# A Mamba, FFN, attention and MoE block on one core: second step sizes ahead of the scan, layer statistics on ScalarE, Silu ahead of the weight casts

## Chip, cores and metric

One core of one Trainium2 chip. The metric is the device time of one execution in microseconds; the median of three runs is given.

## The reference

Two batches of 512 tokens, hidden size 512, float32. Four residual blocks, each `x + layernorm(f(layernorm(x)))` for the first three (the fourth ends in its own layer norm):

```python
# 1: selective scan (D_IN 1024, 16 states)
x, gate = split(h @ W_in.T); x = silu(causal_conv4(x))
ts, B, C = rms(x @ W_x.T)                 # 32, 16, 16 columns
dt = softplus(ts @ W_dt.T + b_dt); A = -exp(A_log)
state = state * exp(dt * A) + (dt * u) * B ; y = sum_n(state * C)
out = ((y + x * D) * silu(gate)) @ W_out.T
# 2: 4-bit GPTQ FFN, 1376 inner columns, group size 128
w = q * scale - (zero + 1) * scale ; out = (silu(x @ Wg) * (x @ Wu)) @ Wd
# 3: attention whose scores are 16 x 16 within each token
# 4: relu^2 FFN plus a routed low-rank path, then layer norm
```

## The kernel before

The scan runs as 128 pairs (16 chunks of 128 channels, 8 pairs each). For each pair ScalarE makes the decays exp(dt A) into PSUM, GpSimd multiplies dt*u with B, VectorE scans over time, and VectorE (87 pairs) or GpSimd (41) multiplies with C; TensorE sums over states and does all other products of this stage in between, in a ring of three PSUM banks. For every chunk but the first, dt and dt*u are stored to DRAM and loaded back spread over the partitions; the first chunk is spread by TensorE. The order of every engine's work is fixed in the program, and side work (layer norms, convolution, gates, output product) is put between the pairs. The FFN behind it works through 11 column tiles for each batch; in the first batch each turn also unpacks 4-bit weights loaded into four staging slots, scales them (VectorE), casts them to a high half (ScalarE) and makes the low half (VectorE), since each product is made of three float16 products.

Of the kernel before, what the change touches and what calls it, by code (L numbers as in the profile page):

```python
# [17 lines left out]
NT = L // P  # L18
# [141 lines left out]
def build(nc, x_in, ident_in, meanmat_in, shift_in, shifts_in, w_in, conv_in, par_in, alog_in, wx_in, wdt_in,  # L160
# [15 lines left out]
    with ExitStack() as ctx:  # L176
# [26 lines left out]
        mask = at("mask", 26.875, [SG])  # L203
        nmr = at("nmr", 26.90625, [NT])
        fnmr = at("fnmr", 26.9375, [NT])
        nmr1 = at("nmr1", 206.25, [NT])
# [186 lines left out]
        out_done = sem("out_done")  # L393
        nmr_ready = sem("nmr_ready")
        fnmr_ready = sem("fnmr_ready")
        on_ready = sem("on_ready")
# [61 lines left out]
        def _(sp_):  # L458
# [141 lines left out]

            wait_taken(sp_, ("out", 1, NT - 1))
            stage(3)
# [420 lines left out]
        def _(dve):  # L1023
# [98 lines left out]
            def normed_ssm(b):  # L1122

                dve.wait_ge(rr_ready, b + 1)
                dve.tensor_tensor(ssmn[0:64, :], ssm[0:64, :], rr[0:64, :], ALU.mult).then_inc(ssmn_ready, 1)

# [109 lines left out]
            dve.tensor_scalar(aneg[:], aneg[:], -1.0, -TINY, ALU.mult, ALU.min).then_inc(a_ready, 1)  # L1236
            inv_std(("ssm", 1), NT)
            norm_tile("ssm", 1, 0, xn)
            norm_tile("ssm", 1, 1, xn)
# [3 lines left out]
            for n, (dst, done) in enumerate([(rep_dt, spread_dt), (rep_du, spread_du)]):  # L1243
                for h in range(2):
                    dve.wait_ge(spread_done, 2 * n + h + 1)
                    dve.tensor_copy(dst[:, 0, 2 * h, :], psum[:, 2 * h, :]).then_inc(done[h], 1)
            dve.wait_ge(z_stored, 64)

            for i in range(NPAIR):
                cc, q = divmod(i, QP)  # L1250
                scan(i)
                if not on_pool(i):
                    times_c(i)
                if cc and q == 1:
                    take_y(cc - 1)
                if i == 1:
                    dt_sum(1)
                if cc + 2 < NCH and q == (6 if cc == DT_LATE else 5):
                    dt_sum(cc + 2)
                if i == pair_of(("tr", "ssm", 1, 0)) + 3:  # L1260
                    norm_tile("ssm", 1, 2, xn)
                    norm_tile("ssm", 1, 3, xn)
                if i == pair_of(("ms", 1)) + 2:
                    normed_ssm(1)
                if i == pair_of(("out", 0, NT - 1)) + 4:
                    for t in range(NT):
                        wait_taken(dve, ("out", 0, t))
                    stats(("out", 0), [obuf[0][:, t, :] for t in range(NT)])
                if i == pair_of(("out", 0, NT - 1)) + 7:
                    inv_std(("out", 0), NT)  # L1270
                    n = LN[("out", 0)]
                    dve.scalar_tensor_tensor(nmr[:], mv[:, n, :, 0], -1.0, rstd[:, n, :], ALU.mult, ALU.mult)\
                        .then_inc(nmr_ready, 1)
                if i == pair_of(("out", 0, NT - 1)) + 14:
                    dve.wait_ge(out_done, NT)
                    stats(("ffn", 0), x_tiles(0))
                if i == pair_of(("out", 0, NT - 1)) + 18:
                    inv_std(("ffn", 0), NT)
                    n = LN[("ffn", 0)]
                    dve.scalar_tensor_tensor(fnmr[:], mv[:, n, :, 0], -1.0, rstd[:, n, :], ALU.mult, ALU.mult)\  # L1280
                        .then_inc(fnmr_ready, 1)
                for t in range(NT):
                    if i == pair_of(("tr", "ffn", 0, t)) + 3:
                        low_turned(0, [t])
# [138 lines left out]
            for i in range(IC):  # L1423
                ffn_times(0, i)
                if i == 0:
                    scaled(2)
                if i + 3 < IC:
                    unpack(i + 3)
                ffn_low(0, i)
                if i + 2 < IC:  # L1430
                    low_weights(i + 2)
                if i + 3 < IC:
                    scaled(i + 3)
                if i == 0:
                    for t in range(NT):
                        wait_taken(dve, ("out", 1, t))
                    stats(("out", 1), [obuf[1][:, t, :] for t in range(NT)])
                if i == 1:
                    inv_std(("out", 1), NT)
                    n = LN[("out", 1)]  # L1440
                    dve.scalar_tensor_tensor(nmr1[:], mv[:, n, :, 0], -1.0, rstd[:, n, :], ALU.mult, ALU.mult)\
                        .then_inc(nmr_ready, 1)
                if i == 5:
                    dve.wait_ge(out_done, NB * NT)
                    stats(("ffn", 1), x_tiles(1))
                if i == 6:
                    inv_std(("ffn", 1), NT)
                    n = LN[("ffn", 1)]
                    dve.scalar_tensor_tensor(fnmr1[:], mv[:, n, :, 0], -1.0, rstd[:, n, :], ALU.mult, ALU.mult)\
                        .then_inc(fnmr_ready, 1)  # L1450
                if i >= TURN_FIRST:
                    low_turned(1, [i - TURN_FIRST])

# [111 lines left out]
        def _(act):  # L1565
# [87 lines left out]
            def inv_rms(b):  # L1653

                item = ("ms", b)
                wait_work(act, item)
                act.activation(rr[0:64, :], bank(item)[0:64, :], ACT.Ln, bias=epst[0:64, 1:2])\
                    .then_inc(taken_sem(item), 1)
                wait_taken(act, item)
                act.activation(rr[0:64, :], rr[0:64, :], ACT.Exp, scale=-0.5).then_inc(rr_ready, 1)  # L1660

# [48 lines left out]
            def take_out(t):  # L1710
                item = ("out", 0, t)
                wait_work(act, item)
                act.copy(obuf[0][:, t, :], bank(item)).then_inc(taken_sem(item), 1)

            def take_partial(t):
                item = ("part", t)
                wait_work(act, item)
                act.copy(obuf[1][:, t, :], bank(item)).then_inc(taken_sem(item), 1)

            def norm_ffn(t):  # L1720
# [73 lines left out]
            sp_log(0)  # L1794
            for n, (dst, done) in enumerate([(rep_dt, spread_dt), (rep_du, spread_du)]):
                for h in range(2):
                    act.wait_ge(spread_done, 2 * n + h + 1)
                    act.copy(dst[:, 0, 2 * h + 1, :], psum[:, 2 * h + 1, :]).then_inc(done[h], 1)
            act.wait_ge(a_ready, 2)
# [17 lines left out]
            for i in range(NPAIR):  # L1817
                cc, q = divmod(i, QP)
                decay(i)
                if i == 1:  # L1820
                    sp_abs(1)
                    sp_exp(1)
                    sp_log(1)
                if i in (1, 2, 3):
# [11 lines left out]
                for t in range(NT):  # L1836
                    if i == pair_of(("tr", "ssm", 1, t)) + 3:
                        take_turned("ssm", 1, t, xT)
                    if i == pair_of(("out", 0, t)) + 4:
                        take_out(t)  # L1840
                    if i == pair_of(("tr", "ffn", 0, t)) - 1:
                        norm_ffn(t)
# [38 lines left out]
                if i in (7, 2 * QP, pair_of(("cv", 1, 3)) + 5, pair_of(("cv", 1, 7)) + 5,  # L1881
                         pair_of(("gate", 1, 3)) + 9, pair_of(("gate", 1, 7)) + 7):
                    act.preload_act_table_set(LOG_EXP)
                if i == pair_of(("out", 0, NT - 1)) + 6:
                    root(("out", 0), NT)
                if i in (pair_of(("out", 0, NT - 1)) + 8, pair_of(("out", 0, NT - 1)) + 9):
                    first = 2 * (i - pair_of(("out", 0, NT - 1)) - 8)
                    for t in range(first, first + 2):
                        norm_out(0, t)
                if i == pair_of(("out", 0, NT - 1)) + 16:  # L1890
                    root(("ffn", 0), NT)

# [57 lines left out]
            for k in range(NB * IC):  # L1950
                b, i = divmod(k, IC)
                if TURN_FIRST < k < IC:
                    high_turned(1, [k - TURN_FIRST - 1])
                if 0 < k < IC - 2:
                    high_weights(k + 2)
                ffn_silu(k)
                ffn_high(k)
                if k == 0:
                    high_weights(2)
                if k + 3 < IC:  # L1960
                    whole(k + 3)
                if k == IC - 1:
                    high_turned(1, [NT - 1])
                    take16(0)
                if b == 1 and i == 4:
                    for t in range(NT):
                        take_turned("att", 0, t, xTa[0])
                if k == 0:
                    act.preload_act_table_set(LOG_EXP)
# [94 lines left out]
        def _(pool):  # L2064
            def dt_times_u(cc):
                b, c = divmod(cc, DC)
                wait_taken(pool, ("dt", cc))
                if cc == 1:
                    pool.wait_ge(spread_done, 4)
                if cc > 1:  # L2070
                    pool.wait_ge(rep_stored, 32 * (cc - 1))
                pool.tensor_tensor(du_t[:], dt_t[:], u[b][:, c, :], ALU.mult).then_inc(dut_ready, 1)
# [41 lines left out]
            for i in range(NPAIR):  # L2114
# [3 lines left out]
                if i + DBS < NPAIR:  # L2118
                    times_b(i + DBS)
                if i == 1:  # L2120
                    dt_times_u(1)
                if cc + 2 < NCH and q == (7 if cc == DT_LATE else 6):
# [135 lines left out]
```

## Time and profile before

| | us |
|---|---|
| median of 3 runs (lowest, highest) | 885.98 (881.44, 886.86) |
| the profiled execution: time, span | 884.88, 883.1 |
| busy over the span: TensorE, VectorE, ScalarE, GpSimd | 699.1, 703.3, 448.6, 497.5 |

| stretch, us | TensorE | VectorE | ScalarE | GpSimd | granted clock |
|---|---|---|---|---|---|
| 104 to 200 | 84.39 | 93.33 | 72.31 | 92.42 | 0.91 |
| 200 to 300 | 75.19 | 97.46 | 62.19 | 95.12 | 0.88 |
| 300 to 400 | 66.36 | 97.32 | 55.99 | 95.63 | 0.75 |
| 531 to 623 | 74.24 | 65.24 | 47.74 | 9.54 | 0.93 |

The second table gives busy microseconds of each engine in a stretch. The first three stretches lie in the scan, the last in the first batch of the quantized FFN. In the rows below DVE is VectorE, ACT is ScalarE, PE is TensorE and POOL is GpSimd; a bracket at the end of a row holds the engine's idle time before it and what ended it.

### The profile page before, as it was taken

What the parts mean: (1) busy time and instruction counts of PE and PEld (TensorE: products, weight loads), DVE (VectorE), ACT (ScalarE), POOL (GpSimd) and SP (SyncE); (2) the same over time, 40 slices, a digit from 0 to 9 for tenths busy, and PEclk for the clock granted to TensorE, in tenths of its full rate; (3) what the DMA queues carried; (4) which work ended last, traced back from release to release, by engine and by line L of the source; (5) the groups of instructions that cost most, each with busy time, mean ns of one, the idle gap of its engine ahead of it and who ended that gap; (6) DMA issues with size and microseconds to landing.
All of it is one profiled execution on the core that took longest, in us unless ns stands there. A gap on an engine that the chain in (4) does not pass through costs nothing. (4 is left out here: it accounts for less than half of the span.)

```text
span 883.1 us, 8261 instructions
## 1 busy us (share of the span) xinstructions
PE 699.1 (79%) x2732; PEld 323.1 (37%) x2732; DVE 703.3 (80%) x716; ACT 448.6 (51%) x732; POOL 497.5 (56%) x261
## 2 busy tenths in 40 slices
PE   5988569998587877456548696878999978999895
PEld 4532123332122322011113132324445435787774
DVE  5777999999999999999999977876274654576657
ACT  3564677787557665554644344555334444422331
POOL 1428999999899999899999600400002122331152
PEclk9999779999888989568759788989999989999998
DMA  9132412333516354223334058550030020000011
GB/s 281 42 102 84 150 49 75 120 120 114 175 48 203 131 174 132 88 95 119 120 107 131 0 164 232 175 159 1 1 144 1 1 95 1 1 0 1 1 49 48
DMA packets 40946, 82.40 MB, mean 93 GB/s; under 512 B 6711, under 2 KB 8160, under 8 KB 40648
## 3 DMA queue, kind: packets, MB, share of 16 engines
q1 hardware_dynamic: 40904, 81.87, 28.8%
q8 instruction: 22, 0.36, 0.2%
q14 instruction: 20, 0.16, 0.1%
HBM read 70.65 MB, written 11.21 MB: 93 GB/s over the span
## 5 line engine op out<-in xcount | busy, mean ns | idle before, releaser
L2088 POOL TENSOR_TENSOR dbu<-rep_du,bc 128x1024 f32<-128x1024 f32 x128 | 298.9, 2359 | 4.3 <-DVE psum L1092 3.0
L1706 ACT ACTIVATE psum<-rep_dt,aneg 128x512 f32<-128x512 f32 x256 | 166.1, 682 | 143.6 <-DVE hc L1103 116.4
L1092 DVE TENSOR_TENSOR_SCAN psum<-psum,dbu 128x1024 f32<-128x1024 f32 x87 | 198.7, 2284 | 7.0 <-ACT psum L1706 5.0
L875 PE MATMUL psum<-hc,stk 128*32 128x512 f32 x512 | 87.1, 759 | 62.9 <-DVE hc L1103 37.0
L1103 DVE TENSOR_TENSOR hc<-psum,bc 128x1024 f32<-128x1024 f32 x87 | 106.5, 1224 | 3.0
L2097 POOL TENSOR_TENSOR hc<-hc,bc 128x1024 f32<-128x1024 f32 x41 | 96.6, 2355 | 16.5 <-DVE hc L1092 16.3
L1092 DVE TENSOR_TENSOR_SCAN hc<-psum,dbu 128x1024 f32<-128x1024 f32 x41 | 93.5, 2280 | 8.0 <-ACT psum L1706 6.1
L652 PE MATMUL psum<-xf_hi,gu_hi 128*128 128x512 f16 x176 | 69.8, 396 | 17.3 <-ACT sg L1925 16.8
L652 PE MATMUL psum<-xf_hi,gu_lo 128*128 128x512 f16 x176 | 69.5, 395 | 0.0
L652 PE MATMUL psum<-xf_lo,gu_hi 128*128 128x512 f16 x176 | 69.5, 395 | 0.0
L1302 DVE TENSOR_TENSOR it<-sg,psum 128x512 f32<-128x512 f32 x22 | 15.1, 687 | 58.4 <-issue 20.3
L2168 POOL TENSOR_TENSOR h<-h 128x512 f32<-128x512 f32 x16 | 18.4, 1147 | 75.3 <-ACT h L2013 75.3
L867 PE MATMUL psum<-u,diag 128*32 128x512 f32 x128 | 24.5, 850 | 44.6 <-DVE u L1119 23.2
L652 PE MATMUL psum<-xT,w_g 128*128 128x512 f32 x112 | 55.6, 642 | 4.1 <-DVE dt_t L1111 4.1
L875 PEld LDWEIGHTS psum<-hc,stk 128*32 128x32 f32 x512 | 12.8, 121 | 119.1 <-issue 64.9
L2132 POOL TENSOR_TENSOR x<-x,obuf 128x512 f32<-128x512 f32 x4 | 9.5, 2405 | 60.4 <-ACT obuf L1731 60.4
L2139 POOL TENSOR_TENSOR w_gate_lo<-w_gate,w_gate_hi 128x32 fp32r<-128x32 f32 x1 | 0.7, 697 | 68.2 <-ACT w_gate_hi L1983 68.2
L2152 POOL TENSOR_TENSOR w_up_lo<-w_up,w_up_hi 128x1024 fp32r<-128x1024 f32 x4 | 9.5, 2373 | 50.9 <-ACT w_up_hi L1917 50.9
L900 PE MATMUL psum<-d_hi,it_hi 128*128 128x512 f16 x88 | 33.4, 379 | 5.1 <-DVE it_lo L1312 5.1
L652 PEld LDWEIGHTS psum<-xT,w_g 128*128 128x128 f32 x112 | 22.1, 207 | 39.4 <-issue 32.7
L1577 ACT ACTIVATE std<-mv,epst 128x1 f32<-128x1 f32 (+1 forms) x27 | 7.9, 293 | 52.3 <-DVE mv L1038 52.2
L1932 ACT CAST it_hi<-it 128x512 f16<-128x512 f32 x22 | 13.6, 618 | 39.9 <-DVE it L1302 39.9
(242 smaller groups left out, 1475.6 us busy)
## 6 DMA issues: line engine op xcount, KB each, us to landing
rep_dt<-rep_scratch SPq DMA_DIRECT2D x60, 256.0 KB, 3.3
rep_du<-rep_scratch SPq DMA_DIRECT2D x60, 256.0 KB, 4.3
cw<-c_scratch SPq DMA_DIRECT2D x11, 768.0 KB, 6.7
qw<-qgu_in SPq DMA_DIRECT2D x11, 512.0 KB, 4.7
bc<-bc_scratch SPq DMA_DIRECT2D x16, 256.0 KB, 4.7
rep_scratch<-du_t SPq DMA_DIRECT2D x15, 256.0 KB, 2.0
rep_scratch<-dt_t SPq DMA_DIRECT2D x15, 256.0 KB, 2.3
qw<-qd_in SPq DMA_DIRECT2D x11, 256.0 KB, 5.0
```

The source lines that it names most:

```text
L652: last = pe.matmul(bank(item)[0:rows, cols], lhsT, rhs, start=(n == 0), stop=(n == len(parts) - 1))
L867: last = pe.matmul(y_rows(k), diag[:, k * P // KH:(k + 1) * P // KH], u[b][:, c, :], start=True, stop=False)
L875: last = pe.matmul(y_rows(k), stk[:], hc[:, (i + k // 2) % HCS, k % 2, :], start=False, stop=(s == GN - 1))
L900: last = pe.matmul(psum[:, t, :], v, w, start=(i == 0 and n == 0), stop=(i == IC - 1 and n == 2))
L1092: dve.tensor_tensor_scan(h, a, dbu[:, i % DBS].rearrange("p e t -> p (e t)"), 0.0, ALU.mult, ALU.add)\
L1103: dve.tensor_tensor(hc[:, i % HCS], psum[:, two, :], bc[:, GN + n, :].unsqueeze(1).broadcast_to([P, 2, L]), ALU.mult)\
L1302: dve.tensor_tensor(it[:, k % 2, :], sg[:, k % 2, :], bank(("u", b, i)), ALU.mult)\
L1706: last = act.activation(psum[:, 2 * (i % 2) + e, :], rep_dt[:, cc % 2, k, :], ACT.Exp, scale=aneg[:, k, c, n:n + 1])
L1932: act.copy(it_hi[:, k % 2, :], it[:, k % 2, :]).then_inc(ithi_done, 1)
L2088: pool.tensor_tensor(dbu[:, i % DBS], rep_du[:, cc % 2, k:k + 2, :], bc[:, n, :].unsqueeze(1).broadcast_to([P, 2, L]), ALU.mult).then_inc( ...
L2097: pool.tensor_tensor(hc[:, i % HCS], hc[:, i % HCS], bc[:, GN + n, :].unsqueeze(1).broadcast_to([P, 2, L]), ALU.mult)\
L2168: pool.tensor_tensor(h2[:, k % 2, :], h1[:, k % 2, :], h1[:, k % 2, :], ALU.mult)\
```

## The change

- The second chunk's dt sum and its product with u are made ahead of the scan, by VectorE; the product was GpSimd's, and ScalarE's logarithm chain for it moves ahead too.
- Two of the four norms of the second batch go from VectorE to ScalarE. The mean and variance of two layer norms within the scan go from VectorE's statistics instructions to ScalarE's accumulating activations, with their scale and bias.
- The inverse RMS stays in its PSUM bank, where VectorE's product reads it.
- In the FFN's first batch ScalarE does the Silu and the high half ahead of the weight casts and the transposed tiles; statistics, roots and the products of mean and scale move by up to one turn; the fourth staging slot is filled when TensorE is done with the output product, not when VectorE has taken it.

```diff
@@ -202,6 +202,11 @@
         stk = at("stk", 26.75, [P // SG])
         mask = at("mask", 26.875, [SG])
         nmr = at("nmr", 26.90625, [NT])
+        snmr = at("snmr", 26.96875, [NT])
+        asum = at("asum", 19, [NT])
+        avar = at("avar", 19.03125, [NT])
+        nmean = at("nmean", 19.0625, [NT])
+        spare = at("spare", 185, [H])
         fnmr = at("fnmr", 26.9375, [NT])
         nmr1 = at("nmr1", 206.25, [NT])
         fnmr1 = at("fnmr1", 206.5, [NT])
@@ -598,7 +604,7 @@
                 sp_.wait_ge(wlo_d, i - SLOTS + 1)
                 stage(i)
 
-            wait_taken(sp_, ("out", 1, NT - 1))
+            wait_work(sp_, ("out", 1, NT - 1))
             stage(3)
             for i in range(SLOTS, IC):
                 stage_again(i)
@@ -1121,8 +1127,12 @@
 
             def normed_ssm(b):
 
+                item = ("ms", b)
                 dve.wait_ge(rr_ready, b + 1)
-                dve.tensor_tensor(ssmn[0:64, :], ssm[0:64, :], rr[0:64, :], ALU.mult).then_inc(ssmn_ready, 1)
+                dve.tensor_tensor(ssmn[0:64, :], ssm[0:64, :], bank(item)[0:64, :], ALU.mult)\
+                    .then_inc(ssmn_ready, 1)
+                dve.wait_ge(ssmn_ready, b + 1)
+                dve.nop().then_inc(taken_sem(item), 1)
 
             def unpack(i):
 
@@ -1235,6 +1245,9 @@
             dve.wait_ge(a_ready, 1)
             dve.tensor_scalar(aneg[:], aneg[:], -1.0, -TINY, ALU.mult, ALU.min).then_inc(a_ready, 1)
             inv_std(("ssm", 1), NT)
+            n = LN[("ssm", 1)]
+            dve.scalar_tensor_tensor(snmr[:], mv[:, n, :, 0], -1.0, rstd[:, n, :], ALU.mult, ALU.mult)\
+                .then_inc(snmr_ready, 1)
             norm_tile("ssm", 1, 0, xn)
             norm_tile("ssm", 1, 1, xn)
             dt_sum(0)
@@ -1244,6 +1257,12 @@
                 for h in range(2):
                     dve.wait_ge(spread_done, 2 * n + h + 1)
                     dve.tensor_copy(dst[:, 0, 2 * h, :], psum[:, 2 * h, :]).then_inc(done[h], 1)
+            dt_sum(1)
+            wait_taken(dve, ("dt", 1))
+            dve.wait_ge(spread_done, 4)
+            dve.tensor_tensor(du_t[:], dt_t[:], u0[:, 1, :], ALU.mult).then_inc(dut_ready, 1)
+            dve.wait_ge(dut_ready, 1)
+            dve.memset(dt_t[:, 0:1], BIG).then_inc(dut_ready, 1)
             dve.wait_ge(z_stored, 64)
 
             for i in range(NPAIR):
@@ -1253,32 +1272,10 @@
                     times_c(i)
                 if cc and q == 1:
                     take_y(cc - 1)
-                if i == 1:
-                    dt_sum(1)
                 if cc + 2 < NCH and q == (6 if cc == DT_LATE else 5):
                     dt_sum(cc + 2)
-                if i == pair_of(("tr", "ssm", 1, 0)) + 3:
-                    norm_tile("ssm", 1, 2, xn)
-                    norm_tile("ssm", 1, 3, xn)
                 if i == pair_of(("ms", 1)) + 2:
                     normed_ssm(1)
-                if i == pair_of(("out", 0, NT - 1)) + 4:
-                    for t in range(NT):
-                        wait_taken(dve, ("out", 0, t))
-                    stats(("out", 0), [obuf[0][:, t, :] for t in range(NT)])
-                if i == pair_of(("out", 0, NT - 1)) + 7:
-                    inv_std(("out", 0), NT)
-                    n = LN[("out", 0)]
-                    dve.scalar_tensor_tensor(nmr[:], mv[:, n, :, 0], -1.0, rstd[:, n, :], ALU.mult, ALU.mult)\
-                        .then_inc(nmr_ready, 1)
-                if i == pair_of(("out", 0, NT - 1)) + 14:
-                    dve.wait_ge(out_done, NT)
-                    stats(("ffn", 0), x_tiles(0))
-                if i == pair_of(("out", 0, NT - 1)) + 18:
-                    inv_std(("ffn", 0), NT)
-                    n = LN[("ffn", 0)]
-                    dve.scalar_tensor_tensor(fnmr[:], mv[:, n, :, 0], -1.0, rstd[:, n, :], ALU.mult, ALU.mult)\
-                        .then_inc(fnmr_ready, 1)
                 for t in range(NT):
                     if i == pair_of(("tr", "ffn", 0, t)) + 3:
                         low_turned(0, [t])
@@ -1427,6 +1424,16 @@
                 if i + 3 < IC:
                     unpack(i + 3)
                 ffn_low(0, i)
+                if i == 2:
+                    inv_std(("out", 1), NT)
+                    n = LN[("out", 1)]
+                    dve.scalar_tensor_tensor(nmr1[:], mv[:, n, :, 0], -1.0, rstd[:, n, :], ALU.mult, ALU.mult)\
+                        .then_inc(nmr_ready, 1)
+                if i == 6:
+                    inv_std(("ffn", 1), NT)
+                    n = LN[("ffn", 1)]
+                    dve.scalar_tensor_tensor(fnmr1[:], mv[:, n, :, 0], -1.0, rstd[:, n, :], ALU.mult, ALU.mult)\
+                        .then_inc(fnmr_ready, 1)
                 if i + 2 < IC:
                     low_weights(i + 2)
                 if i + 3 < IC:
@@ -1435,21 +1442,13 @@
                     for t in range(NT):
                         wait_taken(dve, ("out", 1, t))
                     stats(("out", 1), [obuf[1][:, t, :] for t in range(NT)])
-                if i == 1:
-                    inv_std(("out", 1), NT)
-                    n = LN[("out", 1)]
-                    dve.scalar_tensor_tensor(nmr1[:], mv[:, n, :, 0], -1.0, rstd[:, n, :], ALU.mult, ALU.mult)\
-                        .then_inc(nmr_ready, 1)
-                if i == 5:
+                if i == 4:
                     dve.wait_ge(out_done, NB * NT)
                     stats(("ffn", 1), x_tiles(1))
-                if i == 6:
-                    inv_std(("ffn", 1), NT)
-                    n = LN[("ffn", 1)]
-                    dve.scalar_tensor_tensor(fnmr1[:], mv[:, n, :, 0], -1.0, rstd[:, n, :], ALU.mult, ALU.mult)\
-                        .then_inc(fnmr_ready, 1)
-                if i >= TURN_FIRST:
-                    low_turned(1, [i - TURN_FIRST])
+                if i > TURN_FIRST:
+                    low_turned(1, [i - TURN_FIRST - 1])
+
+            low_turned(1, [NT - 1])
 
             for i in range(IC):
                 ffn_inner(1, i)
@@ -1654,10 +1653,8 @@
 
                 item = ("ms", b)
                 wait_work(act, item)
-                act.activation(rr[0:64, :], bank(item)[0:64, :], ACT.Ln, bias=epst[0:64, 1:2])\
-                    .then_inc(taken_sem(item), 1)
-                wait_taken(act, item)
-                act.activation(rr[0:64, :], rr[0:64, :], ACT.Exp, scale=-0.5).then_inc(rr_ready, 1)
+                link(act.activation(rr[0:64, :], bank(item)[0:64, :], ACT.Ln, bias=epst[0:64, 1:2]))
+                act.activation(bank(item)[0:64, :], rr[0:64, :], ACT.Exp, scale=-0.5).then_inc(rr_ready, 1)
 
             def sp_abs(cc):
                 item = ("dt", cc)
@@ -1710,12 +1707,45 @@
             def take_out(t):
                 item = ("out", 0, t)
                 wait_work(act, item)
-                act.copy(obuf[0][:, t, :], bank(item)).then_inc(taken_sem(item), 1)
+                act.activation(obuf[0][:, t, :], bank(item), ACT.Identity, accum_out=asum[:, t:t + 1])\
+                    .then_inc(taken_sem(item), 1)
 
             def take_partial(t):
                 item = ("part", t)
                 wait_work(act, item)
                 act.copy(obuf[1][:, t, :], bank(item)).then_inc(taken_sem(item), 1)
+
+            def norm_ssm(t):
+                n = XN[("ssm", 1, t)]
+                back = [k for k, v in XN.items() if v == n - 2][0]
+                wait_work(act, ("tr",) + back)
+                act.wait_ge(snmr_ready, 1)
+                act.activation(xn[:, n % 2, :], x[:, NT + t, :], ACT.Identity, bias=snmr[:, t:t + 1],
+                               scale=rstd[:, LN[("ssm", 1)], t:t + 1]).then_inc(xn_ready, 1)
+
+            def sums(t):
+                act.wait_ge(out_done, t + 1)
+                link(act.activation(spare[:], x[:, t, :], ACT.Identity, accum_out=asum[:, t:t + 1]))
+
+            def less_mean():
+                link(act.activation(nmean[:], asum[:], ACT.Copy, scale=-1.0 / H))
+
+            def squares(group, t, tile):
+                ins = act.activation(spare[:], tile, ACT.Square, bias=nmean[:, t:t + 1], accum_out=avar[:, t:t + 1])
+                if t < NT - 1:
+                    link(ins)
+                else:
+                    ins.then_inc(stats_ready, 1)
+
+            def own_root(group, dst, done):
+                n = LN[group]
+                act.wait_ge(stats_ready, n + 1)
+                link(act.activation(std[:, n, 0:NT], avar[:], ACT.Ln, bias=epst[:, 0:1], scale=1.0 / H))
+                act.activation(rstd[:, n, 0:NT], std[:, n, 0:NT], ACT.Exp, scale=-0.5).then_inc(std_ready, 1)
+                act.wait_ge(std_ready, n + 1)
+                for t in range(NT):
+                    ins = act.activation(dst[:, t:t + 1], nmean[:, t:t + 1], ACT.Copy, scale=rstd[:, n, t:t + 1])
+                ins.then_inc(done, 1)
 
             def norm_ffn(t):
 
@@ -1792,10 +1822,15 @@
             sp_abs(0)
             sp_exp(0)
             sp_log(0)
-            for n, (dst, done) in enumerate([(rep_dt, spread_dt), (rep_du, spread_du)]):
-                for h in range(2):
-                    act.wait_ge(spread_done, 2 * n + h + 1)
-                    act.copy(dst[:, 0, 2 * h + 1, :], psum[:, 2 * h + 1, :]).then_inc(done[h], 1)
+            for h in range(2):
+                act.wait_ge(spread_done, h + 1)
+                act.copy(rep_dt[:, 0, 2 * h + 1, :], psum[:, 2 * h + 1, :]).then_inc(spread_dt[h], 1)
+            sp_abs(1)
+            sp_exp(1)
+            for h in range(2):
+                act.wait_ge(spread_done, h + 3)
+                act.copy(rep_du[:, 0, 2 * h + 1, :], psum[:, 2 * h + 1, :]).then_inc(spread_du[h], 1)
+            sp_log(1)
             act.wait_ge(a_ready, 2)
 
             def take_fc1t(k):
@@ -1817,10 +1852,6 @@
             for i in range(NPAIR):
                 cc, q = divmod(i, QP)
                 decay(i)
-                if i == 1:
-                    sp_abs(1)
-                    sp_exp(1)
-                    sp_log(1)
                 if i in (1, 2, 3):
                     keep_gate(0, i)
                 if q == 4 and cc + 1 < NCH:
@@ -1838,6 +1869,8 @@
                         take_turned("ssm", 1, t, xT)
                     if i == pair_of(("out", 0, t)) + 4:
                         take_out(t)
+                    if t >= 2 and i == pair_of(("tr", "ssm", 1, 0)) + 3:
+                        norm_ssm(t)
                     if i == pair_of(("tr", "ffn", 0, t)) - 1:
                         norm_ffn(t)
                     if i == pair_of(("tr", "ffn", 0, t)) + 3:
@@ -1881,14 +1914,33 @@
                 if i in (7, 2 * QP, pair_of(("cv", 1, 3)) + 5, pair_of(("cv", 1, 7)) + 5,
                          pair_of(("gate", 1, 3)) + 9, pair_of(("gate", 1, 7)) + 7):
                     act.preload_act_table_set(LOG_EXP)
-                if i == pair_of(("out", 0, NT - 1)) + 6:
-                    root(("out", 0), NT)
+                last = pair_of(("out", 0, NT - 1))
+                if i == last + 4:
+                    wait_taken(act, ("out", 0, NT - 1))
+                    less_mean()
+                    squares(("out", 0), 0, obuf[0][:, 0, :])
+                    squares(("out", 0), 1, obuf[0][:, 1, :])
+                if i == last + 5:
+                    squares(("out", 0), 2, obuf[0][:, 2, :])
+                    squares(("out", 0), 3, obuf[0][:, 3, :])
+                if i == last + 6:
+                    own_root(("out", 0), nmr, nmr_ready)
+                if i in (last + 12, last + 13):
+                    sums(2 * (i - last - 12))
+                    sums(2 * (i - last - 12) + 1)
+                if i == last + 14:
+                    less_mean()
+                    squares(("ffn", 0), 0, x[:, 0, :])
+                    squares(("ffn", 0), 1, x[:, 1, :])
+                if i == last + 15:
+                    squares(("ffn", 0), 2, x[:, 2, :])
+                    squares(("ffn", 0), 3, x[:, 3, :])
                 if i in (pair_of(("out", 0, NT - 1)) + 8, pair_of(("out", 0, NT - 1)) + 9):
                     first = 2 * (i - pair_of(("out", 0, NT - 1)) - 8)
                     for t in range(first, first + 2):
                         norm_out(0, t)
-                if i == pair_of(("out", 0, NT - 1)) + 16:
-                    root(("ffn", 0), NT)
+                if i == last + 16:
+                    own_root(("ffn", 0), fnmr, fnmr_ready)
 
             def whole(i):
 
@@ -1949,23 +2001,21 @@
             high_weights(1)
             for k in range(NB * IC):
                 b, i = divmod(k, IC)
+                ffn_silu(k)
+                ffn_high(k)
+                if k + 2 < IC:
+                    high_weights(k + 2)
+                if k + 3 < IC:
+                    whole(k + 3)
                 if TURN_FIRST < k < IC:
                     high_turned(1, [k - TURN_FIRST - 1])
-                if 0 < k < IC - 2:
-                    high_weights(k + 2)
-                ffn_silu(k)
-                ffn_high(k)
-                if k == 0:
-                    high_weights(2)
-                if k + 3 < IC:
-                    whole(k + 3)
                 if k == IC - 1:
                     high_turned(1, [NT - 1])
                     take16(0)
                 if b == 1 and i == 4:
                     for t in range(NT):
                         take_turned("att", 0, t, xTa[0])
-                if k == 0:
+                if k == 1:
                     act.preload_act_table_set(LOG_EXP)
                     root(("out", 1), NT)
                 if k in (2, 3):
@@ -2065,10 +2115,7 @@
             def dt_times_u(cc):
                 b, c = divmod(cc, DC)
                 wait_taken(pool, ("dt", cc))
-                if cc == 1:
-                    pool.wait_ge(spread_done, 4)
-                if cc > 1:
-                    pool.wait_ge(rep_stored, 32 * (cc - 1))
+                pool.wait_ge(rep_stored, 32 * (cc - 1))
                 pool.tensor_tensor(du_t[:], dt_t[:], u[b][:, c, :], ALU.mult).then_inc(dut_ready, 1)
                 pool.wait_ge(dut_ready, 2 * cc - 1)
                 pool.memset(dt_t[:, 0:1], BIG).then_inc(dut_ready, 1)
@@ -2117,8 +2164,6 @@
                     times_c(i)
                 if i + DBS < NPAIR:
                     times_b(i + DBS)
-                if i == 1:
-                    dt_times_u(1)
                 if cc + 2 < NCH and q == (7 if cc == DT_LATE else 6):
                     dt_times_u(cc + 2)
                 if i in (pair_of(("out", 0, NT - 1)) + 9, pair_of(("out", 0, NT - 1)) + 11):
```

## Rows read from the trace of the kernel before

**Rows 1.** Windows: us, then busy us (instructions) of PE, PEld, DVE, ACT, POOL; clock, DMA.

```profile
400.00:500.00 100.00, 63.66 (x234) 18.68 (x232) 99.28 (x63) 53.08 (x87) 96.80 (x47) 0.79 0.32 105
```

**Rows 2.** Timeline, front of the scan and first FFN batch: start, us, instruction [idle before].

```profile
82.57 0.60 ACT L1670 ACTIVATE dt_t<-psum 128x512 f32<-128x512 f32 x1 [4.96 <-DMA rep_scratch<-dt_t]
84.53 2.29 DVE L1092 TENSOR_TENSOR_SCAN hc<-psum,dbu 128x1024 f32<-128x1024 f32 x1 [6.06 <-ACT psum L1706]
...
530.22 1.02 DVE L1131 TENSOR_SCALAR qw<-qw,shift 128x1536 int32<-128x1536 int32 x1 [2.75 <-DMA cw<-c_scratch]
...
561.49 0.69 DVE L1302 TENSOR_TENSOR it<-sg,psum 128x512 f32<-128x512 f32 x1 [2.13 <-ACT sg L1925]
```

**Rows 3.** Groups of VectorE by shape, 100 to 520 us: busy us, mean ns.

```profile
L1062 DVE TENSOR_SCALAR xn<-x,mv,rstd 128x512 f32<-128x512 f32 x2 | 4.0, 2058 | 0.0
...
L1125 DVE TENSOR_TENSOR ssmn<-ssm,rr 64x512 f32<-64x512 f32 x1 | 2.9, 2857 | 0.0
...
L1035 DVE BATCH_NORM_STATS2 bst<-x 128x6 f32<-128x512 f32 x4 | 2.5, 677 | 0.0
```

More of the change, by code:

```diff
@@ L394, in build @@
         nmr_ready = sem("nmr_ready")
+        snmr_ready = sem("snmr_ready")
         fnmr_ready = sem("fnmr_ready")
```

## The prediction

> The change acts in two stretches with different bounds. In the scan (65 to 505 us) VectorE sets the pace and GpSimd follows closely: from 400 to 500 us they are busy 99.28 and 96.80 us [rows 1].
>
> Front of the scan: GpSimd makes the second product with u only behind its fifth product with B, so ScalarE waits 4.96 us for the store of it, and the scan behind waits 6.06 us [rows 2]. With the product made ahead of the scan both waits go. The price is two VectorE instructions of about 0.69 us and the logarithm chain on ScalarE, mostly overlapped; I take 0.8 us. Net, about 5 us.
>
> Inside the scan VectorE loses two norms of 2.06 us, eight statistics instructions of 0.68 us [rows 3], small products and aggregations of about 2.6 us together, and part of the 2.86 us RMS product: about 13 us. Not all of it can come back. By the windows of the table GpSimd has only some 16 us of idle time from 104 to 500 us, and ScalarE's longer groups (a mean and two squares, near 2 us) will delay some decays. I count 8 us.
>
> First FFN batch: one turn of its loop takes 8.7 to 9.7 us, because the Silu stands behind the weight casts, which wait for VectorE's scaling; VectorE then idles 2.13 us for the Silu [rows 2]. With the Silu first VectorE needs about 7 us a turn, and TensorE, 36 matmuls at 0.216 us, 7.8 us: TensorE becomes the bound. The fourth stage, issued nearly 4 us earlier, also removes VectorE's 2.75 us wait for its data [rows 2]. The batch's last down product ended near 631 us; carried through I get 611 to 616 us, of which I count 17 us of gain.
>
> Sum: 5 + 8 + 17 = 30 us, so 856 us. Behind this stretch nothing changes.
>
> The strongest way to the other side: ScalarE's chained squares and sums hold back decays by 1 to 2 us some ten times, and in the FFN the casts, now behind the Silu, make VectorE's low halves wait as long as the Silu did; then both gains vanish and the kernel takes about 895 us.

## The result and the profile after

| | before | after |
|---|---|---|
| median, us (lowest, highest) | 885.24 (881.44, 886.86), 4 runs | 856.98 (856.12, 858.43), 4 runs |
| ratio to before, 95% interval | | 0.9688 (0.9654 to 0.9723) |
| span of the profiled execution, us | 883.1 | 855.2 |

The two traces can be laid side by side at points that both have. A gain is the time of before less that of after.

| point | before, us | after, us | gain, us |
|---|---|---|---|
| 1st scan starts | 65.20 | 66.04 | -0.84 |
| 5th scan starts | 84.53 | 78.62 | 5.91 |
| 9th scan starts | 97.99 | 92.71 | 5.28 |
| 17th, behind the moved norms | 127.01 | 117.78 | 9.23 |
| 33rd | 180.43 | 174.08 | 6.35 |
| 53rd, behind the RMS product | 249.78 | 241.57 | 8.21 |
| 89th, behind the output's statistics | 370.26 | 357.62 | 12.64 |
| 93rd, among the FFN norm's statistics | 383.43 | 374.77 | 8.66 |
| last (128th) scan | 501.05 | 490.11 | 10.94 |
| second FFN batch, first product of Silu and up | 636.87 | 611.80 | 25.07 |
| end of the span | 883.1 | 855.2 | 27.9 |

So 10.9 us come from the scan, 14.1 us from the stretch between it and the second FFN batch, and 2.8 us from behind, where the program is the same. The first scan does not show the price of the moved work alone: among the traces of this kernel and its variants it starts between 65.15 and 66.55 us. Counted from VectorE's copies of the first chunk just ahead of it (61.94 us before, 62.06 after), it starts 0.72 us later.

The windows of the kernel after, in the form of [rows 1] (us, then busy us of PE, PEld, DVE, ACT and POOL, granted clock, DMA):

```profile
104.00:200.00 96.00, 88.17 (x294) 32.20 (x294) 88.94 (x54) 74.29 (x132) 92.23 (x45) 0.93 0.26 89
200.00:300.00 100.00, 77.17 (x267) 23.31 (x268) 99.03 (x62) 64.17 (x98) 98.26 (x49) 0.86 0.44 148
300.00:400.00 100.00, 66.36 (x221) 18.91 (x221) 92.87 (x57) 66.41 (x127) 98.27 (x51) 0.75 0.40 131
```

From 200 to 300 us both VectorE and GpSimd are nearly full. From 104 to 200 us VectorE is less busy than before (88.94 of 96 us, it was 93.33): not all that it lost was turned into time. From the 9th to the last scan VectorE's work shrinks from 394.41 to 381.51 us, by 12.9 us, and the stretch from 403.06 to 397.40, by 5.7 us; GpSimd is busy 386.2 and 386.1 us of it. From 300 to 400 us ScalarE has 66.41 us of work where it had 55.99.

The timeline of the kernel after. The first two rows answer to the ScalarE and VectorE waits of [rows 2]: the fifth scan has no bracket now, it waits for nothing.

```profile
73.54 0.59 ACT L1667 ACTIVATE dt_t<-psum 128x512 f32<-128x512 f32 x1
...
78.62 2.28 DVE L1098 TENSOR_TENSOR_SCAN hc<-psum,dbu 128x1024 f32<-128x1024 f32 x1
...
122.43 2.29 DVE L1098 TENSOR_TENSOR_SCAN hc<-psum,dbu 128x1024 f32<-128x1024 f32 x1 [1.10 <-ACT psum L1703]
...
139.42 2.29 DVE L1098 TENSOR_TENSOR_SCAN hc<-psum,dbu 128x1024 f32<-128x1024 f32 x1 [0.91 <-PE psum L881]
...
230.94 0.67 DVE L1132 TENSOR_TENSOR ssmn<-ssm,psum 64x512 f32<-64x512 f32 x1
...
371.46 0.63 ACT L1728 ACTIVATE spare<-x 128x512 f32<-128x512 f32 x1 [3.30 <-POOL x L2173]
...
374.77 2.30 DVE L1098 TENSOR_TENSOR_SCAN psum<-psum,dbu 128x1024 f32<-128x1024 f32 x1 [3.29 <-ACT psum L1703]
```

The RMS product, 2857 ns in [rows 3], takes 0.67 us. Its second operand now comes from PSUM. The last two rows are a new chain: ScalarE waits for GpSimd's residual addition to sum it, and VectorE waits 3.29 us for the decay behind that sum.

In the FFN's first batch of the kernel after, VectorE's row of an inner turn and its wait for the stage's data, in the form of [rows 2]:

```profile
515.25 1.01 DVE L1141 TENSOR_SCALAR qw<-qw,shift 128x1536 int32<-128x1536 int32 x1
...
547.82 0.67 DVE L1299 TENSOR_TENSOR it<-sg,psum 128x512 f32<-128x512 f32 x1
...
565.63 0.69 DVE L1299 TENSOR_TENSOR it<-sg,psum 128x512 f32<-128x512 f32 x1 [1.01 <-ACT sg L1977]
```

Both waits of [rows 2], 2.75 and 2.13 us, are gone; 1.01 us stays in the two turns in which ScalarE also computes a root. What TensorE waited for in this stretch, before (522 to 631 us; who waited for whom, us in total, times, longest):

```profile
PE psum L652 <- ACT sg L1925: 16.8, 7, 5.7
PE psum L900 <- DVE it_lo L1312: 3.7, 1, 3.7
PE psum L652 <- DVE gu_lo L1146: 0.4, 1, 0.4
```

and after (510 to 606 us):

```profile
PE psum L652 <- DVE xf_lo L1166: 5.0, 3, 4.4
PE psum L906 <- DVE it_lo L1309: 3.9, 3, 1.5
PE psum L658 <- ACT sg L1977: 1.0, 3, 0.4
PE psum L658 <- DVE gu_lo L1156: 0.4, 1, 0.4
```

TensorE's wait for the Silu falls from 16.8 to 1.0 us. A new wait of 5.0 us (the transposes, for a bank that VectorE now empties a turn later) takes a part of it back: all rows together fall from 20.9 to 10.3 us.

The waits are not all of the gain. The windows between the first products of Silu and up of the two batches (columns as above), before:

```profile
524.12:636.87 112.75, 92.32 (x410) 40.63 (x409) 71.41 (x88) 54.38 (x72) 9.54 (x4) 0.94 0.43 125
```

after:

```profile
511.99:611.80 99.81, 89.95 (x410) 39.78 (x409) 72.71 (x88) 52.91 (x72) 8.23 (x4) 0.98 0.50 132
```

and with the FFN's first batch put back, as in the first experiment below:

```profile
512.23:626.46 114.23, 94.38 (x410) 41.25 (x409) 71.38 (x89) 54.47 (x72) 9.54 (x4) 0.93 0.44 124
```

The same 410 matmuls keep TensorE busy 2.4 us less after than before, at a granted clock of 0.98 instead of 0.94; its idle time falls by 10.6 us (20.43 to 9.86). The 1.2 us that are left of the 14.1 lie between the last scan and this window, where TensorE is busy 18.28 us for 19.50 with the same 62 matmuls, at 0.78 for 0.74.

### The profile page after: what moved, and what is told of

Same layout as the page of the kernel before. It is cut to its first block and busy times, and to the rows that moved or that the text cites. A ratio compares the mean times of both kernels' runs of the same rounds, so it can differ in the third digit from the quotient of the medians.

```text
span 855.2 us, 8287 instructions
## 1 busy us (share of the span) xinstructions
PE 697.4 (82%) x2732; PEld 321.5 (38%) x2732; DVE 692.5 (81%) x699; ACT 459.2 (54%) x772; POOL 495.4 (58%) x259
## 5 line engine op out<-in xcount | busy, mean ns | idle before, releaser
L881 PEld LDWEIGHTS psum<-hc,stk 128*32 128x32 f32 x512 | 12.9, 122 | 116.6 <-issue 68.5
L658 PE MATMUL psum<-xT,w_x 128*128 128x512 f32 x64 | 31.4, 636 | 3.3 <-ACT u L1631 1.8
```

Source lines behind the costliest of these rows:

```text
L658: last = pe.matmul(bank(item)[0:rows, cols], lhsT, rhs, start=(n == 0), stop=(n == len(parts) - 1))
L881: last = pe.matmul(y_rows(k), stk[:], hc[:, (i + k // 2) % HCS, k % 2, :], start=False, stop=(s == GN - 1))
```

## Experiments

All six kernels are variants of the kernel after. Beside them the kernel before took 886.17 us (882.24 us on the chip on which the fourth stage's and the step sizes' kernels ran), against 885.24 us above, so a difference of two medians is uncertain by a few us; the points in the traces are the better measure of a part. "Ahead" below is how much earlier than in the kernel before the second FFN batch's first product of Silu and up starts in the trace (25.07 us in the kernel after).

### The FFN's first batch put back, the scan kept

The edits of the next two runs together, and the four low halves of the transposed tiles in their old turns.

> The kernel after, with everything of the change inside the quantized FFN's first batch and its fourth staging load put back, and all scan changes kept. Theory: the FFN's order is worth the 14.1 us by which the two traces differ between the end of the scan (10.9 us ahead) and the end of the batch (25.1 us ahead), so about 871 us (ratio to before 0.984). Rival: a good part of the 14 us is an after-effect of the faster scan (higher granted clock, an earlier start of the output product); then 862 to 866 us.

Measured: 871.65 us (870.82 to 873.18), ratio 0.9839 (0.9804 to 0.9874). The last scan starts at 490.15 us as before the edit (490.11), the second batch's product at 626.46 us, 10.41 us ahead. The FFN's part of the change is worth 14.7 us in the medians and in the traces (25.07 - 10.41), and 13.4 us by the two ratios (0.9839 - 0.9688). The rival (an after-effect of the faster scan) is out: the scan is as fast and the gain is gone. A higher granted clock is part of what the order gives all the same: with the order put back it is 0.93 in the batch, and TensorE is busy 4.4 us longer with the same matmuls (94.38 for 89.95).

### Only the Silu behind the weight casts again

```diff
-                ffn_silu(k)
-                ffn_high(k)
-                if k + 2 < IC:
-                    high_weights(k + 2)
-                if k + 3 < IC:
-                    whole(k + 3)
                 if TURN_FIRST < k < IC:
                     high_turned(1, [k - TURN_FIRST - 1])
+                if 0 < k < IC - 2:
+                    high_weights(k + 2)
+                ffn_silu(k)
+                ffn_high(k)
+                if k == 0:
+                    high_weights(2)
+                if k + 3 < IC:
+                    whole(k + 3)
```

> The kernel after, with only ScalarE's order in a turn put back: transposed tiles and weight casts ahead of the Silu; the roots and statistics in their new places, the early staging load kept. Theory: VectorE idles again about 2.1 us in a turn for the Silu, a turn takes 8.7 to 9.7 us, the kernel 864 to 868 us. Rival: what helped was that the roots no longer wait for the statistics and that the stage came early; then at most 860 us.

Measured: 870.81 us (870.56 to 872.2), ratio 0.9829 (0.98 to 0.9857), 14.03 us ahead. Slower than the theory's range (864 to 868): it had reckoned the idle time of the plain turns and not that a root costs more here, and 2.6 us of the difference lie behind the batch (246.0 us for 243.4). The timeline of this kernel shows the idle times:

```profile
571.29 1.28 ACT L1977 ACT_TABLE_LOAD   x1
...
573.22 0.69 DVE L1299 TENSOR_TENSOR it<-sg,psum 128x512 f32<-128x512 f32 x1 [3.54 <-ACT sg L1977]
582.03 0.69 DVE L1299 TENSOR_TENSOR it<-sg,psum 128x512 f32<-128x512 f32 x1 [2.12 <-ACT sg L1977]
```

The 2.12 us of a plain turn is back, and so is TensorE's wait for the Silu (12.0 us in this stretch). In a turn with a root, whose table is exchanged for the Silu's again only behind the casts, VectorE idles 3.54 us. The order alone is worth 11.0 us of the trace (25.07 - 14.03) with the rest in its new place. The rival (at most 860 us) is out.

### Silu ahead, but roots, statistics and the stage in their old places

```diff
-            wait_work(sp_, ("out", 1, NT - 1))
+            wait_taken(sp_, ("out", 1, NT - 1))
             stage(3)
...
-                if k == 1:
+                if k == 0:
                     act.preload_act_table_set(LOG_EXP)
                     root(("out", 1), NT)
...
-                if i == 4:
+                if i == 5:
                     dve.wait_ge(out_done, NB * NT)
                     stats(("ffn", 1), x_tiles(1))
```

The two products of mean and scale on VectorE are also back in their old places (behind the scaling of turns 1 and 6).

> The kernel after, with the Silu ahead kept, but roots, statistics and the products of mean and scale of the FFN's batch 0 in their old turns and the fourth stage loaded late. Theory (the Silu's order carries it): VectorE still waits for a root once or twice, 3 to 6 us each, but TensorE has work for part of that; 859 to 862 us. Rival (the places carry it): 864 us or more.

Measured: 866.42 us (863.13 to 867.95), ratio 0.9771 (0.9736 to 0.9806), 18.99 us ahead, although this trace's scan ends 1.29 us earlier than in the kernel after. The theory that the Silu's order carries it alone (859 to 862 us) is refuted: the time is in the rival's range, and it stays above the theory's without the 2.5 us by which the part behind the batch is longer here (245.9 us for 243.4). In its timeline:

```profile
517.50 1.02 DVE L1141 TENSOR_SCALAR qw<-qw,shift 128x1536 int32<-128x1536 int32 x1 [3.65 <-DMA cw<-c_scratch]
...
526.35 0.30 ACT L1576 ACTIVATE std<-mv,epst 128x4 f32<-128x4 f32 x1 [5.02 <-DVE mv L1044]
...
528.88 0.69 DVE L1299 TENSOR_TENSOR it<-sg,psum 128x512 f32<-128x512 f32 x1 [2.57 <-issue]
```

The root's wait for the statistics is 5.02 us, as it was in the kernel before (at 539.07 us), and stands in front of the next Silu as it did there; the new order alone does not take it away. Corrected for the earlier scan, the places are worth 7.4 us (25.07 - 18.99 + 1.29) when the Silu is ahead; when it is behind they are worth 3.6 us (14.03 - 10.41). The order is worth 7.3 us (18.99 - 1.29 - 10.41) without them and 11.0 us with them. The 3.6 and the 7.3 us hold also what the low halves' move of a turn is worth, since it is put back only in the first experiment. The two belong together.

### Only the fourth stage loaded late

The first changed line of the diff above alone.

> The kernel after, with only the fourth staging load put back behind VectorE's taking of the last output product. Theory: VectorE waits again 3 to 4 us for its data in the FFN's first turn, and as TensorE has no slack any more the time reaches the end: 860 to 861 us. Rival: the load's delay is made up in the turns behind it, and the 9.4 us that the run with the places put back lost came from the roots alone; then within 1 us of 857 us.

Measured: 859.17 us (858.91 to 860.82) as the median of three executions, ratio 0.9729 (0.9694 to 0.9764). A fourth execution took 1708.98 us, with matmuls of 838 ns where they take 392 in the kernel before, and is left out; the only trace of this kernel is of that one. The late load costs 2.2 us by the medians and 3.6 us by the ratios (0.9729 - 0.9688). That lies between the theory (860 to 861) and the rival (within 1 us of 857), nearer to the theory, and the intervals of the two ratios overlap (0.9694 to 0.9764 and 0.9654 to 0.9723), so the price is not settled. That the late load brings VectorE's wait for its data back is seen in the two traces that have it with other edits, 3.65 us above and 3.10 us with the whole batch put back.

### The FFN norm's statistics in the scan back on VectorE

```diff
-                if i in (last + 12, last + 13):
-                    sums(2 * (i - last - 12))
-                    sums(2 * (i - last - 12) + 1)
...
-                    own_root(("ffn", 0), fnmr, fnmr_ready)
+                    root(("ffn", 0), NT)
...
+                if i == pair_of(("out", 0, NT - 1)) + 14:
+                    dve.wait_ge(out_done, NT)
+                    stats(("ffn", 0), x_tiles(0))
+                if i == pair_of(("out", 0, NT - 1)) + 18:
+                    inv_std(("ffn", 0), NT)
```

> The kernel after, with the statistics of the FFN's layer norm in the scan (batch 0) back on VectorE; those of the output's layer norm stay on ScalarE. Theory: on ScalarE they lose time, since ScalarE waits 3.3 us for GpSimd's additions and holds a decay for which VectorE then waits 3.3 us; put back, the scan ends 1 to 2 us earlier, about 855.5 us. Rival: GpSimd is without a break there, so VectorE's waits cost nothing, and 3.9 us more work of VectorE delays the end of the scan by 0 to 3 us: 857 to 860 us.

Measured: 857.39 us (856.08 to 858.04), ratio 0.9672 (0.9644 to 0.97); the kernel after has 0.9688. Inconclusive between the two theories and telling all the same: moving these statistics changed the time by nothing that can be measured. In the trace the last scan starts at 489.89 us (490.11 in the kernel after), with a first scan 0.47 us later, so the scan itself is 0.7 us shorter with them on VectorE; but the second batch's product starts at 612.83 us, 1.03 us later than in the kernel after.

### The second chunk's step sizes back in the scan

```diff
-            dt_sum(1)
-            wait_taken(dve, ("dt", 1))
-            dve.wait_ge(spread_done, 4)
-            dve.tensor_tensor(du_t[:], dt_t[:], u0[:, 1, :], ALU.mult).then_inc(dut_ready, 1)
...
+                if i == 1:
+                    dt_sum(1)
...
+                if i == 1:
+                    dt_times_u(1)
```

ScalarE's three instructions for it and GpSimd's waits are back as well.

> The kernel after, with the second chunk's step sizes and their product with u put back into the scan (the sum on VectorE behind the second pair, the product on GpSimd behind its fifth product with B). Theory: the 6.06 us wait of the scan for a decay comes back and nothing later makes it up, since VectorE sets the pace; the scan ends 5 to 6 us later, the kernel takes 862 to 863 us. Rival: slack of the later chunks (VectorE ahead of GpSimd and of TensorE by the norms and statistics that it lost) swallows it; then at most 859.5 us.

Measured: 864.13 us (861.93 to 865.86), ratio 0.9772 (0.9734 to 0.981), somewhat above the theory's 862 to 863. In the timeline of this kernel:

```profile
84.05 2.29 DVE L1098 TENSOR_TENSOR_SCAN hc<-psum,dbu 128x1024 f32<-128x1024 f32 x1 [4.24 <-ACT psum L1699]
```

The wait for the decay is back, 4.24 us long, and the 9th scan and the last one start 4.79 and 5.11 us later than in the kernel after (97.50 and 495.22 us). Not all of this is the edit's. VectorE's copies of the first chunk, ahead of the scan, start 1.23 us later in this trace (63.29 for 62.06), and counted from them the 9th scan starts 3.6 us later and the last one 3.9. It is less than the 5.4 us between the traces of before and after, counted in the same way, because ScalarE goes on 2.47 us after the store's issue here (79.61 to 82.08) and 4.32 us after it in the kernel before (78.25 to 82.57). Nothing behind made the wait up: the theory's mechanism holds, and the rival is out by the trace. The medians differ by 7.1 us; the part behind the FFN's first batch took 246.5 us in this trace and 243.4 in that of the kernel after.

## Why the prediction was right

The forecast was 856 us (845 to 870), faster; the kernel took 856.98 us. Both mechanisms were right and the sum holds, its terms less so: two of them were 5 us too high together, and 2.8 us came from behind, where it had put nothing. That these partly cancel is luck.

- **Main cause.** Of the 27.9 us between the traces, 14.1 come from the quantized FFN's first batch and its approach, 10.9 from the scan and 2.8 from behind. In that batch ScalarE's Silu no longer stands behind casts of weights that VectorE has yet to scale, a root no longer waits for its statistics ahead of the next Silu, and the fourth staging load comes early enough for VectorE: with all of this put back the kernel took 871.65 us, 14.7 us more. The scan is shorter because its fifth scan no longer waits 6.06 us for a decay and because VectorE has 12.9 us less to do from the 9th scan on.
- **Front of the scan, forecast 5 us: mechanism right, size 3.6 to 5.4 us.** The step was that the scan's 6.06 us wait for a decay, caused by a late product on GpSimd and by ScalarE's wait for a store behind it, goes for a price of about 0.8 us. The price is 0.72 us, counted from the copies ahead of the scan, though the product took VectorE 1.21 us and not 0.69. Counted so, the 9th scan starts 5.4 us earlier than before. With only this part put back the scan waited 4.24 us for a decay again, the 9th scan started 3.6 us later, the last one 3.9, and the kernel took 864.13 us. The two sizes differ by how long that store took, 4.32 us from issue to ScalarE's next step before and 2.47 us in that run.
- **Inside the scan, forecast 8 us of the 13 us that VectorE loses: too much.** It is 5.7 us (10.94 - 5.28), read from the traces, of 12.9 us. The moved norms gave 4.0 us (9.23 - 5.28) and 2.9 of them were gone by the 33rd pair, where VectorE now waits for decays and for TensorE, busy 88.17 of 96 us. The RMS product gave 1.9 us, as 2.86 us became 0.67. The Trainium skill, page "SBUF — State Buffer", section "SBUF: two separate sides", says that a VectorE instruction with two SBUF inputs and a GpSimd instruction that reads SBUF take turns on one pair of ports. The trace agrees: GpSimd multiplies from SBUF at that time in both kernels and the operand moved to PSUM, and the first batch's product, with both inputs in SBUF too but GpSimd idle, took 0.68 us before. The two sets of statistics gave 2.7 us together (10.94 - 8.21), and the second set nothing: with it back on VectorE the kernel took 857.39 us. On ScalarE its sums wait 3.30 us for GpSimd's additions and VectorE then waits 3.29 us for the decay behind them.
- **The scan's bound.** The prediction named GpSimd's 16 us of idle time as the limit of what comes back. It was not used up: from the 9th to the last scan GpSimd's idle time fell from 16.9 to 11.3 us. What the traces show at the places where the gain shrinks is ScalarE (a decay behind a longer group, 1.10 us) and TensorE (0.91 us) more than GpSimd (0.51 us once). The separate prices of norms, RMS product and the output's statistics rest on the traces; no run took one of them away.
- **First FFN batch, forecast 17 us: the mechanism was right, the size 14.1 us (14.7 by the run).** VectorE's 2.13 us wait for the Silu is gone, the plain turns went from 8.7 to 9.7 us to 6.9 to 8.0, and TensorE's wait for the Silu fell from 16.8 to 1.0 us. Missed was a new wait: VectorE had to take the transposed tiles a turn later, and TensorE waits 5.0 us for their bank. Missed too was the granted clock: between the first products of the two batches it rose from 0.94 to 0.98, and the same 410 matmuls took 89.95 us of TensorE for 92.32; only 10.6 us of the 14.1 are fewer waits, 3.6 us are shorter busy time, 1.2 of them ahead of the batch. The clock went with the order: 0.97 to 0.98 in the three kernels with the new order and places, 0.93 to 0.95 in the four without one or both.
- **"TensorE becomes the bound" in this batch: only in its last third.** From 511.99 to 579.39 us VectorE is busy 64.25 of 67.40 us and TensorE 62.49, and two turns of 6.9 us are shorter than the 7.8 us that were given to TensorE. From there to 611.80 us TensorE is busy 27.46 of 32.41 us and VectorE 8.46.
- **What the prediction gave to the Silu and the fourth stage is not theirs alone.** It does not name the roots and statistics. With the Silu ahead and the roots, statistics and the stage left in their old places the kernel took 866.42 us: a root that waits 5.02 us for statistics stands in front of the next Silu there, as in the kernel before, and the new order does not take it away. With only the Silu put back it took 870.81 us.
- **The fourth stage: its wait right, its worth not settled.** The forecast removed a wait of 2.75 us for its data, and it is gone; two traces with the late load have it back (3.65 and 3.10 us). With the late load alone put back the kernel took 859.17 us, 2.2 us more, and the intervals of the two ratios overlap.
- **"Behind this stretch nothing changes": wrong by 2.8 us in the traces.** Every program from the second FFN batch on is the same, and the gain still grows there from 25.07 to 27.9 us. The same 1012 matmuls kept TensorE busy 219.4 us before and 216.8 after, and the granted clock was lower in parts of it (from the 140th to the 160th us behind that batch's first product 0.94 before, 1.00 after, with TensorE busy throughout and 84 matmuls for 89); why is open.
- **The other side did not come.** The forecast's way to 895 us was that ScalarE's chained squares and sums hold back decays some ten times and that the weight casts, now behind the Silu, make VectorE's low halves wait. Decays are held back four times from the 85th scan on (0.22, 3.29, 0.55 and 0.90 us, 5.0 us together), less than the 7.6 us of statistics and of their products that VectorE was spared there (twice 2.46 and 0.38 us, 0.80 and 1.09 us). A low half waited for its cast once in the batch, 0.20 us.

## What to carry to other kernels

When an engine does a small step on the path (here the Silu) and large steps with slack (weight casts, roots), put the small one first, and look at once at what stands in front of its next turn: the order, and the places of the roots, statistics and staging load, were worth 7.3 and 3.6 us alone and 14.7 us together. Work taken off the engine that sets the pace can be worth less than its busy time (here 5.7 of 12.9 us), since the engine that gets it also feeds the path; ask what the moved step waits for before moving it. A product made once and stored for the next chunk belongs ahead of the loop if an engine's queue would otherwise wait for the store.

## What the runs showed of the hardware

The part from the second FFN batch's first product to the end is the same program in seven traces, and took two lengths: 243.4 us in the kernel after, 242.9 with the FFN's first batch put back and 243.0 with the second set of statistics back on VectorE, but 246.2 us before, 246.0 with only the Silu put back, 245.9 with the roots, statistics and stage put back, and 246.5 with the step sizes put back. It is TensorE's time: the same 1012 matmuls kept it busy 216.8 us in the three short ones and 219.4 to 219.9 in the four long ones. Windows with the same work show the granted clock (from the 95th to the 115th us behind that product, and from the 175th to the 195th; us, then busy us of PE, PEld, DVE, ACT and POOL with their instructions, granted clock, DMA). In the kernel after:

```profile
706.80:726.80 20.00, 16.92 (x71) 10.97 (x69) 10.36 (x27) 9.34 (x16) 5.32 (x3) 0.91 0.01 2
786.80:806.80 20.00, 17.79 (x81) 14.19 (x80) 10.60 (x22) 5.11 (x12) 2.24 (x2) 1.00 0.01 1
```

and with only the Silu put back:

```profile
717.84:737.84 20.00, 16.92 (x66) 11.12 (x65) 10.52 (x27) 8.55 (x14) 5.30 (x3) 0.85 0.01 2
797.84:817.84 20.00, 17.80 (x74) 13.97 (x73) 8.50 (x19) 5.05 (x15) 1.04 (x1) 0.91 0.00 1
```

TensorE is busy as long in both, but the mean granted clock is lower in the second, and fewer matmuls are done in the same time (66 for 71, 74 for 81). What decides between the two is open, also whether it belongs to the kernel or to the single execution, as each kernel has one trace here. A difference of 3 us between two kernels can come from it alone, so the prices of parts above are taken from points in the traces ahead of it. They are not free of the clock: in the first FFN batch it is 0.98 after, 0.94 before and 0.93 with the batch put back, with 89.95, 92.32 and 94.38 us of TensorE for the same 410 matmuls.
